# Splitting the second layer's expert weights on ScalarE and GpSimd instead of on GpSimd alone

### What is the reference?

```python
xn = _layernorm(x, axis=-1)
x = x + _L0_attn_ref(xn, ...) + _L0_ffn_ref(xn, ...)   # sigmoid linear attention; top-1 of 8 experts and a shared expert
xn = _layernorm(x, axis=-1)
x = x + _L1_attn_ref(xn, ...) + _L1_ffn_ref(xn, ...)   # causal softmax attention with q/k norm and rope; top-2 of 8 experts
```

```python
for e in range(E):
    w_e = jnp.sum(probs * (top_i == e), axis=-1)
    h1 = jnp.einsum('bsd,hd->bsh', x, W1[e])
    h2 = jnp.einsum('bsd,hd->bsh', x, W2[e])
    g = h1 * jax.nn.sigmoid(h1) * h2
    y = jnp.einsum('bsh,dh->bsd', g, W3[e])
    out = out + y * w_e[..., None]
```

### Which lines change?

ScalarE makes the four quarters of `high`, ahead of its first copy of a transposed piece; GpSimd makes `low` alone. The first transfer brings the gate and up weights (2 MB); a second one, once `low` is whole, brings the down weights (1 MB) straight to their places, where GpSimd copied them from the back of `experts`. TensorE runs 8, 4 and 4 filling products at the last three steps instead of 11, 8 and 8.

```diff
             "layout0": [("rooted", 7), ("scaled", 15), ("turned", 10), ("part1", 6), ("rest1", 10), ("part2", 6),
-                        ("rest2", 10), ("part3", 11), ("copied1", 8), ("copied2", 8)],
+                        ("rest2", 10), ("part3", 8), ("copied1", 4), ("copied2", 4)],
...
-                pe.wait_ge(experts_set, 1)
+                pe.wait_ge(experts_set, 16)
...
-            sp.dma_start(experts[:], experts1_d).then_inc(experts_in[1], 16)
+            sp.dma_start(experts[:, 0:E * GU], experts1_d[:, 0:E * GU]).then_inc(experts_in[1], 16)
+            sp.wait_ge(experts_low, 4)
+            sp.dma_start(experts[:, 0:E * GU].rearrange("p (e n) -> p e n", e=E)[:, :, 0:2 * D],
+                         experts1_d[:, E * GU:].rearrange("p (e d) -> p e d", e=E)).then_inc(experts_set, 16)
             block_dmas(sp, 1)
...
                 for i in range(4):
                     cols = slice(i * quarter, (i + 1) * quarter)
-                    nc.gpsimd.tensor_copy(high[:, cols].bitcast(F32R), experts[:, cols]).then_inc(experts_high, 1)
                     pool.wait_ge(experts_high, i + 1)
                     nc.gpsimd.tensor_tensor(low[:, cols].bitcast(F32R), experts[:, cols], high[:, cols],
                                             ALU.subtract).then_inc(experts_low, 1)
-                pool.wait_ge(experts_low, 4)
-                downs = experts[:, E * GU:].rearrange("p (e d) -> p e d", e=E)
-                places = experts[:, 0:E * GU].rearrange("p (e n) -> p e n", e=E)[:, :, 0:2 * D]
-                nc.gpsimd.tensor_copy(places, downs).then_inc(experts_set, 1)
...
                 if piece == ("tr", 0, 0):
                     sc.wait_ge(shy_ps, B)
+                    sc.wait_ge(experts_in[1], 16)
+                    quarter = E * GU // 4
+                    for i in range(4):
+                        cols = slice(i * quarter, (i + 1) * quarter)
+                        nc.scalar.activation(high[:, cols].bitcast(F32R), experts[:, cols], ACT.Copy).then_inc(experts_high, 1)
                 take_piece(piece)
```

### What does the profiler show before the change?

How to read it: one execution, slowest core, us unless ns; L and a number is a source line. 1 busy time by engine, 2 the same in 40 slices (tenths; PEclk the granted TensorE clock), 3 DMA queues, 4 the chain that set the end, 5 groups by cost and what they waited for, 6 DMA issues and landing times.

```text
span 500.7 us, 9919 instructions
## 1 busy us (share of the span) xinstructions
PE 438.3 (88%) x3391; PEld 303.8 (61%) x3398; DVE 321.7 (64%) x946; ACT 238.3 (48%) x385; POOL 141.8 (28%) x135
## 2 busy tenths in 40 slices
PE   0897989989997998986798779889969999899995
PEld 0777769669674675866734336434548888655443
DVE  5941484789731665798699989667677777500072
ACT  2351250440524554251003645854766666689883
POOL 1200000004724000588377000177710000077720
PEclk9997999999998999999899888997989999999999
DMA  9990000000110221100510000011112323112211
GB/s 261 363 371 2 0 1 1 2 0 28 49 31 21 70 76 53 28 22 22 213 62 0 1 2 0 8 51 50 54 48 64 90 84 85 54 44 55 54 51 56
DMA packets 37672, 31.65 MB, mean 63 GB/s; under 512 B 4224, under 2 KB 35328, under 8 KB 37376
## 3 DMA queue, kind: packets, MB, share of 16 engines
q1 hardware_dynamic: 31616, 22.20, 14.0%
q0 software_dynamic: 3072, 6.30, 4.4%
q10 hardware_dynamic: 2944, 2.59, 1.6%
HBM read 18.75 MB, written 12.32 MB: 62 GB/s over the span
## 4 chain that ended last, share of the span: by engine, by line
PE 62%; DVE 26%; ACT 5%; issue 4%; DMA 3%; ACTq 0%; DVEq 0%
PE ps L836 8%; PE ps L1100 6%; PE ps L469 6%; PE ps L486 6%; PE ps L463 4%; PE ps L969 4%; PE ps L1082 3%; PE ps L1085 3%; PE ps L1012 3%; PE ps L478 3%; DMA arenaA<-in_wfc 3%; PE ps L456 2%; DVE arenaA L1452 2%; ACT arenaA L813 2%; DVE nt L1225 2%
## 5 line engine op out<-in xcount | busy, mean ns | idle before, releaser
L813 ACT ACTIVATE arenaA<-ps 128x1024 f32<-128x1024 f32 x80 | 80.1, 1034 | 28.1 <-PE ps L1085 27.7
L641 POOL DMA_INDIRECT xs<-sorted_y,slot x32 | 31.6, 988 | 126.0 <-DMA sorted_y<-yb 117.3
L727 ACT ACTIVATE arenaA<-ps 128x1024 f32<-128x1024 f32 x32 | 32.8, 1025 | 70.3 <-PE ps L836 70.3
L1100 PE MATMUL ps<-arenaA,arenaC 128*32 128x256 f32 (+2 forms) x640 | 49.0, 403 | 0.0
L635 POOL DMA_INDIRECT sorted_x<-xn,slot x32 | 31.8, 995 | 60.6 <-DVE slot L1342 51.2
L534 DVE TENSOR_TENSOR act<-sg,ps 128x256 f32<-128x256 f32 x62 | 26.1, 421 | 35.0 <-ACT sg L406 34.1
L486 PEld LDWEIGHTS ps<-experts,aT 128*128 128x128 f32 x248 | 34.7, 190 | 20.2 <-issue 19.2
L635 POOL DMA_INDIRECT sorted_x<-xs,slot x16 | 15.8, 985 | 105.8 <-DVE xs L1458 101.2
L486 PE MATMUL ps<-experts,aT 128*128 x248 | 39.1, 280 | 2.5 <-ACT aT L410 2.5
L836 PE MATMUL ps<-high,low 128*128 128x512 f32 x144 | 39.2, 410 | 0.0
L1082 PE MATMUL ps<-arenaA 64*128 64x512 bf16 (+3 forms) x256 | 32.6, 313 | 5.1 <-ACT arenaA L813 2.6
(11 more groups left out here) (200 smaller groups left out, 869.3 us busy)
## 6 DMA issues: line engine op xcount, KB each, us to landing
experts<-in_experts SPq DMA_DIRECT2D x2, 3072.0 KB, 14.6
xb<-sorted_x SPq DMA_DIRECT2D x62, 64.0 KB, 1.8
sorted_y<-yb SPq DMA_DIRECT2D x62, 64.0 KB, 1.6
sorted_x<-zero SPq DMA_DIRECT2D x1, 2496.0 KB, 23.6
sorted_x<-zero SPq DMA_DIRECT2D x1, 1472.0 KB, 16.7
x<-in_x SPq DMA_DIRECT2D x4, 256.0 KB, 6.3
out_x<-x SPq DMA_DIRECT2D x4, 256.0 KB, 2.3
const<-in_const ACTq DMA_DIRECT2D x1, 640.0 KB, 10.5
```

Of the source, the lines that this page charges most:

```text
L641: pool.indirect_dma_start(out=dst(c), out_offset=None, in_=y_dr[l][:, :], in_offset=bass.IndirectOffsetOnAxis(slot[l + k][:, c:c + 1], 0)) ...
L727: nc.scalar.activation(dst, pair_banks(n), fn).then_inc(unit_out, 1)
L813: nc.scalar.activation(pT[:, n % 4, :].rearrange("p (a n) -> p a n", a=2), pair_banks(n), ACT.Exp, scale=float(1.0 / np.sqrt(np.float32(HD ...
L1100: last = nc.tensor.matmul(bank(4 + gi % 2)[VW * hh:VW * hh + VW, q0:q1], v9[:, b * CPB + kc, g, :], pT[:, (gi * NT + t) % 4, c0:c0 + q1 - q0],
```

### How fast was the old version?

| | |
|---|---|
| time, median of 3 runs (lowest to highest) | 506.02 us (500.24 to 510.27) |
| the profiled execution, and its span | 502.47 us, 500.7 us |
| PE busy | 438.3 us (88%) |
| DVE busy | 321.7 us (64%) |
| ACT busy | 238.3 us (48%) |
| POOL busy | 141.8 us (28%) |
| chain that ended last, by engine | PE 62%; DVE 26%; ACT 5%; issue 4%; DMA 3% |
| transfer of the second layer's experts, 3 MB | issued at 243.2 us, waited for by POOL until 253.64 us |

### What did the forecast say?

VectorE's packing of the first sequence was taken as the bound: 3 to 4 us off it and up to 1 us off the key copies, with VectorE's later chain moving forward equally, gave 502 us, range 496 to 508.

### Faster or slower?

Run time went up by 0.98%.

| | before | after |
|---|---|---|
| median of 10 runs each (lowest to highest) | 505.79 us (500.24 to 510.27) | 507.94 us (506.82 to 509.78) |
| ratio of after to before, 95% interval | | 1.0098 (1.0067 to 1.0129) |
| span of the profiled execution | 500.7 us | 505.7 us |
| POOL busy | 141.8 us | 134.4 us |
| ACT busy | 238.3 us | 242.3 us |

The change made the kernel slower by about 1%, where 502 us and a small gain had been forecast.

What follows compares the result with a forecast made beforehand.

Steps and rivals of the forecast that it cites:

- VectorE's packing: First sequence, 245 to 291 us: chain of waits runs almost wholly over VectorE, so the change is worth what packing gains.
- GpSimd slows VectorE: First cast to end of query copies: 15.8 us beside GpSimd, 4.7 us with it idle, a loss of 11.1 us.
- 7 to 8 us of VectorE's loss: Packing, first sequence: loss left from GpSimd's 9.9 us of subtractions, which still hold VectorE up four times about 2 us.
- The 3 to 4 us that were to come off the packing: Packing of the first sequence: 3 to 4 us saved, with 8.3 us of casts and the copy taken from GpSimd.
- Up to a further us off the key copies: Key copies of the first sequence's packing: up to 1 us saved beyond the 3 to 4 us.
- GpSimd's copy of the down weights: First sequence's packing: 2.0 us counted in the 18.2 us of GpSimd work set beside VectorE's 11.1 us loss.
- the fewer fills end with the earlier copies: TensorE's filling products in the first packing: 11 fewer, said to end with VectorE's earlier copies; no cost counted.
- the transfer of 2 MB: Gate and up weights: 2 MB land before 3, so GpSimd's subtractions start perhaps 3 us earlier.
- The rival that was named: Subtractions stall VectorE 9.9 us, rotation included; 11 missing fills cost TensorE's clock: about 510 us. Slower by over 2%: 0.04.
- ScalarE's quarters: First sequence's packing: ScalarE is idle there, so its quarters delay nothing.
- the 1 MB of down weights: Second transfer: lands long before the blocks need it; no cost counted.

### Why was the prediction wrong?

**The main cause.** The kernel became 1% slower (507.94 us against 505.79) because TensorE reached the transposes of the first sequence 31.1 us after the packing began instead of 25.8, although VectorE had its part ready 2.3 us earlier than before. In front of the transposes, in TensorE's order, stood 58 products that serve only to keep it busy. GpSimd's four subtractions, now without gaps and 3.2 us earlier (7.3 us after the packing began instead of 10.4), fell on the steps in which VectorE rotates the queries and keys and held up three of them; TensorE had nothing for 4.77 us, its clock fell to 1.2 GHz, the products were released late and took 15.36 us. VectorE then had to wait 7.28 us for TensorE, and the second sequence's packing began 52.2 us after the first instead of 48.7. With the 58 cut to 22 and nothing else changed the kernel took 0.990 of the time before; with all 58 kept and GpSimd's start held until the rotation was done, 0.992. From the start of the packing to the end the trace of the changed kernel is 6.9 us longer than that of the kernel before; 3.5 of them are there when the second packing begins, and how the rest arises later stays open. With 22 products the same stretch is 7.3 us shorter than with 58.

**What bounds the stage.** The prediction took VectorE's packing to be all that bounds this stretch. That was right for the kernel before: copies done 25.4, transposes begun 25.8 us after the start. The same two numbers say that the products ended with the copies and not before them (the last at 270.99 us, the copies at 270.38), so that the queue was a second bound at the same place. This was not read.

**GpSimd slows VectorE.** The prediction held that GpSimd's subtractions make VectorE's steps wait. Right. In the changed kernel four of VectorE's steps took 2.66, 2.64, 2.85 and 2.40 us, against 0.49, 0.49, 0.82 and 0.49 alone, one to each GpSimd subtraction. The Trainium skill, "SBUF — State Buffer", section "SBUF: two separate sides", describes the pair of ports that VectorE and GpSimd share as a lock held for a whole instruction, with the other engine blocked; the trace agrees, with steps that end 2.56, 2.88 and 2.56 us apart while a subtraction took 2.59 to 2.92 us, and casts held up as well as subtractions.

**The size of what remains.** The forecast that 7 to 8 us of VectorE's loss would remain was near: 8.3 us in those four steps. The 3 to 4 us that were to come off the packing were somewhat high: 2.3 us to the end of the query copies. Up to a further us off the key copies was too low: they fell from 2.25 to 0.56 us. GpSimd's copy of the down weights (2.0 us), which the prediction set beside the loss up to the query copies, had run beside these and not before them.

**The step that failed: "the fewer fills end with the earlier copies".** The prediction put nothing on TensorE's queue, because the filling products, 11 fewer, were to end when VectorE's earlier copies do. They ended at 274.4 us, 8.2 us after the copies. The argument looked at the number of products (11 fewer are 2.3 us at 0.21 us each, as much as the copies gained) and not at when they are released and at which clock they run. The release came at 15.9 us after the start of the packing instead of 9.6, and even at the full clock 58 products need 12.4 us from there, 28 us in all. A second gain turned into a cost in the same way: the transfer of 2 MB did land earlier than that of 3 MB (7.8 us from issue to ScalarE's start, against 10.4 to GpSimd's), and so moved the subtractions from the splitting of the queries into bf16 parts, where products are plenty, onto the rotation, where 22 products had to last.

**The rival that was named.** The prediction named one way to end slower, at about 510 us: subtractions without gaps stall VectorE through the rotation too, and the 11 missing products cost TensorE its clock in the transposes and first scores. The time was nearly right, and the first half of the mechanism: the subtractions did stall the rotation, for 8.3 us. The second half was wrong, so that the nearness of the number is in part luck. With the 11 put back the ratio was 1.013, and the transposes came 2.2 us later; in the changed kernel the transposes ran at the full clock (granted 1.00 from 274 to 276 us). At the first scores the clock did fall, but in both kernels (0.50 from 280 to 283 us before, from 282 to 288 us after), and from the transposes to the second packing the changed kernel took 21.1 us, the kernel before 22.9.

**What was right.** ScalarE's quarters (3.90 us for four) delayed no work of its own, as it had nothing else until the transposes, and the 1 MB of down weights landed in 5.7 us, some hundred microseconds before its use. Both stand in the two variants that were faster than the kernel before.

### What carries over to other kernels?

Work that only keeps an engine busy is in that engine's order like any other, and its count is tuned to the pace of the engine that releases it; whoever changes that pace, in either direction, must count the queue again, product by product, at the clock that it will have. When two engines hold each other up, ask not only how long but which step is hit: with some 8 us of stalls mostly on VectorE's rotation the kernel was 1% slower than before, with as much on the steps behind it 1% faster. An earlier transfer also moves what it triggers, and here a single wait that put the trigger back was worth 1.8% (from 1.0098 of the time before to 0.9916).

### What was not expected of the hardware?

- Where GpSimd subtractions followed one another without gaps, VectorE got one step in to each of them, whether it had 320 columns or 640: 320 columns (0.49 us alone) took 2.64 us, 640 (0.82 us alone) took 2.85 us.
- A cast of 640 columns took 0.49 us alone, 1.09 us beside a GpSimd cast (in the kernel before) and 2.40 us beside a GpSimd subtraction (in the changed one). Beside the GpSimd cast it ended 0.35 us after that cast did, so this too may be a wait for the whole instruction. ScalarE beside the same subtractions kept its pace: its four quarters of 1024 columns took 1.04 to 1.06 us each, the first of them before the subtractions began.
- TensorE's clock fell in two waits that look alike on VectorE's side (4.77 us in the changed kernel, 5.58 us with the products cut to 22); in the execution with 37 products ahead of the rotation the wait was 0.70 us, and with GpSimd held until the rotation was done 1.33 us, and the clock stayed at 2.4 GHz through both.
